# Block-transpose shuffle of a cross-attention kernel: transfers as 32 runs of 2 KB, issued from two queues

## What was changed

The order of the blocks in `square` becomes (a, i) where it was (i, a), with a the group of 32 target rows and i the key tile, so that each of the 16 transfers of a half moves, for each of 32 partitions, one contiguous run of 2 KB on both sides (before: 4 runs of 512 B). The transpose's write and the read of `pt` in `pv_part` get the matching strides. SyncE keeps the transfers of source groups 0 and 1; ScalarE issues those of groups 2 and 3, at two places of its list. The order of the exponentials and value copies on ScalarE also changes.

```diff
--- before.py
+++ after.py
@@ -88,7 +88,7 @@
         second = ExitStack()
         pp = sb("pp", [128, 8 * D + PW], f32, second)
         pt = sb("pt", [128, 2, 4, 4, 128], f32, second)
-        square = [raw[:, 1 - h].rearrange("p k n -> p (k n)").rearrange("p (b x) -> p b x", b=16) for h in range(2)]
+        square = [raw[:, 1 - h].rearrange("p k n -> p (k n)").rearrange("p (o i x) -> p o i x", o=4, i=4) for h in range(2)]
         excl = pt[:, 1, 3].rearrange("p a c -> p (a c)")[:, 512 - CW:512]
         rl = sb("rl", [128, 2, 8], f32, second)
         second.close()
@@ -331,7 +331,7 @@
                             g = 2 * half + c
                             last = pe.matmul(turned[32 * j:32 * j + 32, g, :].rearrange("p (a q) -> p a q", a=2),
                                              vv[:, (25 * (n // 8) + 3 * (n % 8) + i4) % 4, 128 * g + 32 * j:128 * g + 32 * j + 32],
-                                             pt[:, half, i4, 2 * c:2 * c + 2, 32 * j:32 * j + 32],
+                                             pt[:, half, 2 * c:2 * c + 2, i4, 32 * j:32 * j + 32],
                                              start=(i4 == 0), stop=(i4 == 3))
                 last.then_inc(S["p_pv"], 1)
 
@@ -791,6 +791,16 @@
                     act.wait_ge(S["p_ids"], 3)
                 copy(vv[:, j % 4, :], at("v", j)[:, :]).then_inc(S["a_v"], 1)
 
+            def shuffle(n, half):
+
+                act.wait_ge(S["v_pt"], 8 * n + 4 * half + 4)
+                if n:
+                    act.wait_ge(S["p_pv"], 2 * n - 1 + half)
+                for a in range(2, 4):
+                    for to in range(4):
+                        act.dma_start(pt[32 * to:32 * to + 32, half, a],
+                                      square[half][32 * a:32 * a + 32, to]).then_inc(d_sh[half], 16)
+
             def exps(n, seg, g):
                 b, s = n - 16 * seg, n % 2
                 for p8 in (2 * g, 2 * g + 1):
@@ -813,6 +823,8 @@
                         k_part(n, 0)
                     if n + 1 < 16 * seg + NB:
                         context(n + 1)
+                    if n > 16 * seg:
+                        shuffle(n - 1, 1)
                     if n:
                         k_part(n, 2)
                     if n == 0:
@@ -820,15 +832,17 @@
                         weight_hi(wh[0], raw[:, 0], (d_raw[0], 48))
                     exps(n, seg, 0)
                     exps(n, seg, 1)
+                    exps(n, seg, 2)
                     value(n, values[0])
-                    exps(n, seg, 2)
+                    exps(n, seg, 3)
                     value(n, values[1])
-                    exps(n, seg, 3)
+                    shuffle(n, 0)
                     for j in values[2:]:
                         value(n, j)
                     if not seg and 0 <= n - SPLIT < 2:
                         act.wait_ge(S["v_o"], 2 * (n - SPLIT) + 2)
                         early_hi(n - SPLIT).then_inc(S["a_h"], 1)
+                shuffle(16 * seg + NB - 1, 1)
                 if not seg:
                     for i in range(2, EARLY):
                         act.wait_ge(S["v_o"], 2 * i + 2)
@@ -1190,8 +1204,8 @@
                 if n and j == 0:
                     dve.wait_ge(d_sh[half], 256 * n)
                 c = D * p8 + PW - CW * (n % 8) % 128
-                dve.transpose(square[half][:, :, 32 * j:32 * j + 32],
-                              pp[:, c:c + 512].rearrange("p (b x) -> p b x", b=16)).then_inc(S["v_pt"], 1)
+                dve.transpose(square[half][:, :, :, 32 * j:32 * j + 32].rearrange("p o i x -> p i o x"),
+                              pp[:, c:c + 512].rearrange("p (i o x) -> p i o x", i=4, o=4)).then_inc(S["v_pt"], 1)
 
             def maxima(n, seg, g):
                 b, s = n - 16 * seg, n % 2
@@ -1796,11 +1810,10 @@
                 sp.wait_ge(S["v_pt"], 8 * n + 4 * half + 4)
                 if n:
                     sp.wait_ge(S["p_pv"], 2 * n - 1 + half)
-                of = square[half].rearrange("p (i a) x -> p a i x", a=4)
-                for a in range(4):
+                for a in range(2):
                     for to in range(4):
-                        sp.dma_start(pt[32 * to:32 * to + 32, half, :, a, :],
-                                     of[32 * a:32 * a + 32, to]).then_inc(d_sh[half], 16)
+                        sp.dma_start(pt[32 * to:32 * to + 32, half, a],
+                                     square[half][32 * a:32 * a + 32, to]).then_inc(d_sh[half], 16)
 
             def cross(seg, chunk):
                 first, last = 16 * seg, 16 * seg + NB - 1
```

## The computation

```python
def _L0_xattn_ref(q, k, v, mask, w_q, w_k, w_v, w_o):
    ...
    query, key_, value = proj(q, w_q), proj(k, w_k), proj(v, w_v)      # 16 heads of 32
    scores = jnp.einsum('bhqd,bhkd->bhqk', query, key_) / jnp.sqrt(...)
    scores = jnp.where(mask == 0, jnp.asarray(NEG, dtype=scores.dtype), scores)
    attn = jax.nn.softmax(scores, axis=-1)
    out = jnp.einsum('bhqk,bhkd->bhqd', attn, value)
    out = out.transpose(0, 2, 1, 3).reshape(B, -1, H * D_K)
    return out @ w_o.T
x = x + _L0_xattn_ref(_layernorm(x, axis=-1), ctx_1024, ctx_1024, mask, ...)
```

## Baseline

| what | before |
|---|---|
| time, median of 3 (lowest to highest) | 872.36 us (870.51 to 872.74) |
| profiled execution: its own time; its span | 870.42 us; 868.4 us |
| busy in the span: PE, DVE, ACT, POOL | 692.3, 444.1, 326.3, 287.9 us |
| granted TensorE clock, mean | 0.895 of full speed |
| chain that ended last, by engine | PE 41%, SP's queue 35%, DVE 7%, DMA 7%, issue 5%, ACT 4% |
| costliest link of it | SP's queue at line 1802: 35% |
| shuffle transfers | 512, 64 KB each, 2.1 us from issue to landing |

### One profiled run, no edit

How to read it: one execution, slowest core, us unless ns; L and a number is a source line. 1 busy time by engine, 2 the same in 40 slices (tenths; PEclk the granted TensorE clock), 3 DMA queues, 4 the chain that set the end, 5 groups by cost and what they waited for, 6 DMA issues and landing times.

```text
span 868.4 us, 16195 instructions
## 1 busy us (share of the span) xinstructions
PE 692.3 (80%) x6305; PEld 570.1 (66%) x6305; DVE 444.1 (51%) x1002; ACT 326.3 (38%) x601; POOL 287.9 (33%) x259
## 2 busy tenths in 40 slices
PE   1998777868878978787887779579999976899990
PEld 1876656756757767675766567468877854588870
DVE  5825334334334534543453343155446745789975
ACT  2434324224224322422332232044344643189960
POOL 0004432323323333242334233036012513488630
PEclk9998998798788989998899988789999998599995
DMA  9402343343343444345343422441100256399927
GB/s 295 148 5 76 94 92 91 91 100 93 85 109 88 102 103 90 95 99 123 74 102 97 98 49 62 89 160 62 50 2 2 75 194 243 98 386 402 380 92 290
DMA packets 103993, 108.30 MB, mean 125 GB/s; under 512 B 12244, under 2 KB 78164, under 8 KB 102882
## 3 DMA queue, kind: packets, MB, share of 16 engines
q1 hardware_dynamic: 99506, 98.74, 39.6%
q0 software_dynamic: 4400, 8.41, 2.6%
HBM read 66.13 MB, written 13.44 MB: 92 GB/s over the span
## 4 chain that ended last, share of the span: by engine, by line
PE 41%; SPq 35%; DVE 7%; DMA 7%; issue 5%; ACT 4%; POOL 0%; ACTq 0%; POOLq 0%; DVEq 0%
SPq L1802 35%; PE bank L191 11%; PE bank L192 10%; PE bank L193 10%; DMA pt<-raw 4%; PE bank L332 3%; PE bank L197 3%; ACT pp L800 2%; DVE raw L1193 2%; DMA raw<-in_wq 1%; PE bank L438 1%; DVE x_sb L1614 1%; DMA wr<-scratch_ys 1%; DMA raw<-in_w2q 1%; PE bank L548 1%
## 5 line engine op out<-in xcount | busy, mean ns | idle before, releaser
L1640 POOL TENSOR_SCALAR pp<-pp,rl 128x400 f32<-128x400 f32 x128 | 163.1, 1288 | 317.6 <-DVE rl L1144 317.6
L332 PE MATMUL bank<-pt,vv 128*32 128x64 f32 x2048 | 51.3, 276 | 99.4 <-DMA pt<-raw 99.4
L332 PEld LDWEIGHTS bank<-pt,vv 128*32 128x32 f32 x2048 | 44.4, 147 | 121.1 <-DMA pt<-raw 121.1
L745 ACT ACTIVATE vv<-bank 128x512 f32<-128x512 f32 x50 | 29.9, 598 | 237.9 <-PE bank L332 199.3
L191 PE MATMUL bank<-chi,wk 128*128 128x400 f32 x256 | 97.8, 382 | 0.0
L192 PE MATMUL bank<-clo,wk 128*128 128x400 f32 x256 | 94.8, 370 | 0.0
L193 PE MATMUL bank<-chi,wk 128*128 128x400 f32 x256 | 94.2, 368 | 0.0
L800 ACT ACTIVATE pp<-pp,acc 128x400 f32<-128x400 f32 x128 | 79.0, 619 | 29.2 <-DVE acc L1203 29.2
L1193 DVE STREAM_TRANSPOSE raw<-pp 128x512 f32<-128x512 f32 x128 | 82.8, 684 | 5.1 <-POOL pp L1640 5.1
L191 PE MATMUL bank<-wv,chi 128*128 128x512 f32 x200 | 85.2, 426 | 0.0
L192 PE MATMUL bank<-wv,chi 128*128 128x512 f32 x200 | 82.5, 412 | 0.0
(11 more groups left out here) (235 smaller groups left out, 1335.0 us busy)
## 6 DMA issues: line engine op xcount, KB each, us to landing
pt<-raw SPq DMA_DIRECT2D x512, 64.0 KB, 2.1
wr<-in_We SPq DMA_DIRECT2D x13, 1024.0 KB, 11.3
craw<-in_ctx SPq DMA_DIRECT2D x16, 800.0 KB, 4.5
raw<-in_We SPq DMA_DIRECT2D x8, 1024.0 KB, 10.6
acc<-in_We SPq DMA_DIRECT2D x6, 1024.0 KB, 11.4
scratch_xn<-acc SPq DMA_DIRECT2D x16, 256.0 KB
wr<-scratch_ys SPq DMA_DIRECT2D x8, 512.0 KB, 8.0
x_sb<-in_x SPq DMA_DIRECT2D x2, 1024.0 KB, 8.2
```

The source lines that it names most:

```text
L332: last = pe.matmul(turned[32 * j:32 * j + 32, g, :].rearrange("p (a q) -> p a q", a=2), vv[:, (25 * (n // 8) + 3 * (n % 8) + i4) % 4, 128 ...
L745: return act.activation(dst, src, ACT.Copy)
L1640: pool.tensor_scalar(frame(p8), frame(p8), rl[:, n % 2, p8:p8 + 1], None, ALU.mult).then_inc(S["g_pn"], 1)
```

## Expected

SyncE's issue queue was taken to bound the cross-attention loop; a new cycle through ScalarE of 26.3 to 26.6 us, 3.8 less than 30.3, times 15 saves 57 us: 872 becomes about 816 us, range 798 to 842.

## Timing with the edit

Faster: a run takes 10.4% less time than it did.

The changed kernel takes 783.34 us (median of 4 runs, 778.93 to 784.14) against 872.55 us before, measured beside it. The ratio is 0.8965, with a 95% interval of 0.8922 to 0.9007. The span of the profiled execution fell from 868.4 to 781.1 us, by 87.3 us.

The account below looks back on a forecast made before the run.

Parts of the forecast that it names:

- SyncE's queue sets the cycle: Cross-attention loop: 32 issues of some 0.64 us on SyncE's queue set the pace; the change halves them to 8 per half.
- Longer runs shorten neither issue nor flight: Shuffle transfers of the cross-attention loop: longer runs not expected to shorten an issue (0.64 us) or matter in flight (2.1 us).
- An issue on ScalarE costs what it costs on SyncE: ScalarE's 8 issues per half: priced at SyncE's 0.64 us each, 5.2 us per half, inside its instruction stream.
- The strongest way to slower: ScalarE's issues cost double, near 1.2 us: cycle 31.7 us, 1.4 longer, about 893 us; chance of slower 0.05.
- The new cycle goes through ScalarE: After the transpose: 5.2 us of issues, ScalarE's copies, VectorE's rest of the context and key copy; scores start near 10.4 us.
- From there TensorE needs 10.4 us to the end of the second product: In the new cycle, TensorE runs without a wait from the scores, near 10.4 us, through the second product, at 20.8 us.
- The tail, from the end of the second product to that of the fourth transpose: End of the new cycle: shrinks from 6.8 to about 5.5 us, since exponentials now precede the second value copy.
- A slower-clock part might be spared too: TensorE: fewer stalls should also spare it slow clock afterwards; no size given.
- The cycle before is 30.3 us: Cross-attention loop before the change: a cycle of about 30.8 us, nearer 30.3 averaged, repeating 15 times.
- 57 us forecast: Whole cross-attention loop: 3.8 us saved per cycle, times 15, taking the kernel from 872 to about 816 us.

## Review

### Why the prediction was right in its direction and wrong in its size

The main cause of the measured gain is the split of the issues over two sequencers. Before, each of the 16 steps of the cross-attention loop had all 32 of its transfers issued by SyncE at about 0.64 us each. Its queue alone took 20.5 us of a cycle of 30.78 us (from one step to the next), ahead of a flight, a product and the work that follows it. With 16 on each queue the cycle took 25.36 us on average. The evidence is in two pairs of runs that differ by the split alone. With the long runs and ScalarE's old order, the split took the kernel from 869.87 to 788.56 us. With the old short runs and the new order, it took it from 853.57 to 787.23 us. The whole change took 783.34 us, against 872.55 before. The long runs alone (869.87 us, ratio 0.994) and the new order alone (853.57 us, 0.977) gained 5 and 22 us against the kernel before beside them.

The Trainium skill, page "DMA: Bandwidth & Descriptors", section "Issuing engines are not separate DMA queues", says that transfers started by several engines share the same 16 DMA engines, and that a second issuing engine saves only the sequencer's time, usually small beside the transfer. This trace agrees that it is the sequencer's time that was saved, but not that it is small: one issue is 0.64 us beside a flight of 2.1, but the issues of a queue follow each other where the flights overlap, and 32 of them took 20.5 us.

Point by point:

- *SyncE's queue sets the cycle; 16 fewer issues on it end that.* Right. Its share of the chain went from 35% to 0%.
- *Longer runs shorten neither issue nor flight.* Right, nearly: 0.59 against 0.60 us an issue, 2.0 against 2.1 us a flight, and 5 us in the whole kernel. The same page of the Trainium skill, section "Why small descriptors are slow (HBM only)", holds that transfers between two places in SBUF don't pay for short runs; this trace agrees, as 49,151 fewer packets moved the time by 0.6%.
- *An issue on ScalarE costs what it costs on SyncE; at double the price the kernel would be slower.* The price was right: a median of 613 ns against 593 ns. The strongest way to slower didn't arise. (Its terms add up to a cycle of 31.5 us, where I wrote 31.7.)
- *The new cycle goes through ScalarE: after the fourth transpose its issues, the held value copy, key copy, context copy, then VectorE's rest of the context and key copy, and the scores start at 10.4 us.* The path was right. In a cycle without a long issue the scores started 10.28 us after the transpose (226.05 to 236.33). Over 14 cycles (the last, with no next context to copy, left out) it was between 9.8 and 11.6 us, 10.8 on average.
- *From there TensorE needs 10.4 us to the end of the second product* (scores 0.9, product 1.6, keys 2.3, values 2.8, scores 0.9, product 1.9). This is the step that failed, as a mis-sized term: in the same cycle 236.33 to 245.36 is 9.03 us. I took the products from cycles in which TensorE had just idled for the transfers and ran them at a lower granted clock. Most of the new cycles don't slow: here the products take 1.03 and 1.07 us, at a granted clock of 1.00. In ten of the 14 cycles this stretch took about 9.1 us and in four 10.6, on average 9.5.
- *The tail, from the end of the second product to that of the fourth transpose, shrinks from 6.8 to about 5.5 us.* The fall of 1.3 us was right, but both figures were 0.6 us too long, a second mis-sized term: the new tail is 4.83 us. The chain of before names two transposes ahead of SyncE's next issue, and I took the end of the second. The rows below show that the issue starts as the first of them ends. The tail of before was thus 6.2 us (320.40 to 326.57), and SyncE's 32 issues took 20.5 us and not 20. Of the fall, 0.8 us is due to the order (with the old one the new kernel's tail is 5.62 us). The rest goes with the clock, as tails of before at full clock took about 5.6 us.
- *A slower-clock part might be spared too.* I said so and put no number on it. It is part of the two terms above, most of all of the 0.9 us by which TensorE's stretch was shorter.
- *The cycle before is 30.3 us.* It was 30.78 us over all 15; I took my average from too few stretches. And I counted the 15 cycles alone, while the stretch up to the first step's second product gave 4.4 us more and all that follows the last step's 1.6.

The two rows of the kernel before, VectorE's and then SyncE's:

```profile
325.88 0.69 DVE L1193 STREAM_TRANSPOSE raw<-pp 128x512 f32<-128x512 f32 x1
```

```profile
326.60 0.58 SPq L1802 DMA_DIRECT2D pt<-raw  x1
```

In numbers, of the profiled spans: 57 us forecast; 15 x 0.48 = 7 for the cycle before; 15 x 1.14 = 17 for the cycle after, which averaged 25.36 us where I had 26.5; 6 outside the cycles. That is the 87.3 us measured, and it is why 783 us fell below a range that began at 798. Of the cycle after, 14 of 15 averaged 25.2 us: scores 0.4 us later than forecast, TensorE's stretch 0.9 shorter, the tail 0.7 shorter. The 15th took 28.2.

That fewer stalls leave TensorE more clock is read from the traces, not isolated by a run of its own: in the loop the mean granted clock was 0.88 before, 0.97 after the change, and 1.00 with 12 transfers of a half on SyncE and 4 on ScalarE. Two cycles of the kernel after, next to each other, show what a slow stretch costs. The columns are the bounds, the length, busy time of PE, PEld, DVE, ACT and POOL with their instructions, granted clock, DMA share and GB/s:

```profile
226.05:250.19 24.14, 21.48 (x246) 17.71 (x245) 12.90 (x33) 9.02 (x22) 10.15 (x9) 1.00 0.46 122
250.19:277.06 26.87, 23.07 (x245) 18.98 (x244) 13.00 (x34) 9.22 (x23) 10.18 (x9) 0.94 0.42 111
```

In the second, some of ScalarE's issues took longer and TensorE idled 2.09 us before the scores where it had idled 1.69:

```profile
250.76 1.35 ACTq L801
...
259.53 2.09 issue
261.62 1.04 PE bank L316 x16
262.65 1.86 PE bank L332 x64
```

The product that followed took 1.86 us, not 1.03. The clock has two levels, 1.2 and 2.4 GHz, and 0.94 is a mean of stretches at either. This cycle is 2.7 us longer; the issues account for about 1.1 of that (the held value copy starts 6.16 us after the transpose, not 5.41, and the wait before the scores is 0.4 longer) and the rest, 1.6 us, lies between scores and the second product, where the clock fell. The length of that one wait doesn't decide it, though. Some cycles later the wait before the scores was 2.21 us in one cycle and 2.56 in the one after it, and the first of the two lost clock:

```profile
328.57:354.81 26.24, 23.06 (x245) 19.10 (x244) 13.55 (x34) 9.53 (x23) 10.18 (x9) 0.93 0.43 113
354.81:380.10 25.29, 21.64 (x245) 17.71 (x244) 14.14 (x35) 9.44 (x23) 10.15 (x9) 1.00 0.45 116
```

What in TensorE's work before it decides, these traces leave open.

The Trainium skill, page "TensorE: Matmul & The Clock Gate", section "Part 1: The HAM clock gate", says that a hardware monitor halves the array's clock by how busy it has been; the trace agrees in that the full clock returns once matmuls follow each other again: behind the product of 1.86 us their spacing in the chain falls from 0.33 us to 0.18 (from 266.02 us on).

### What to carry to other kernels

Where the chain of waits shows a row of equal sequencer pieces without a wait between them, count the issues on that queue: many small transfers are paid for at the issuing sequencer, here about 0.64 us each with runs of 512 B as of 2 KB, and moving some to another sequencer took that time off the path here. Then choose the share by what stands behind the issues in the second engine's list, since an equal split needn't be the best one: 12 and 4 took 763 us where 8 and 8 took 783. When a stall ahead of TensorE is removed, price the matmuls behind it by rows at full granted clock, and give the difference a term of its own in the sum. And where a chain merges two instructions ahead of a release, look in the timelines for which of them ended just before the released one started: here it was the first, and 0.6 us of a 6.8 us tail belonged elsewhere.

### What the runs showed of the hardware that was not expected

ScalarE's sequencer issues transfers while the engine computes. In one cycle of the kernel after, the first 8 issues end at 231.40 us and the value copy behind them runs from 231.46 to 232.06. The second 8 issues begin at 231.72, inside that copy, and about three of them run beside the context copy (232.34 to 233.88). I had set 5.2 us of issues and 2.8 us of copies end to end, for an end of all issues at 13.3 us after the transpose; it was 10.7 (236.74). The first 8, which wait for VectorE's transposes, hold back the copies that the next scores need (5.75 us idle before the value copy). The second 8 hold back a key copy as well (2.96 us idle), but it isn't on the chain.

Now and then an issue takes longer than the rest: 1.75 us on SyncE where it issued 12 of a half, 1.35 us on ScalarE in the change, against a median of about 0.6. No run tells what causes it.
